# The first stage of a fused S4D, attention and FFN kernel: one q table swapped by transfers, turned weights read in PSUM, and h rearranged through DRAM

**Trace summary.** The page is one execution under the profiler, slowest core; times in us unless marked ns, Lnnn a source line. Parts: engine busy times, 40 slices in busy tenths (PEclk is TensorE's granted clock), DMA queues, the critical chain, the costliest instruction groups (busy, mean ns, idle before and its releaser), DMA issues.

```text
span 379.8 us, 6702 instructions; the slowest of 8 cores (374.4 to 379.8 us)
## 1 busy us (share of the span) xinstructions
PE 342.9 (90%) x2656; PEld 305.2 (80%) x2656; DVE 250.4 (66%) x384; ACT 211.3 (56%) x395; POOL 78.1 (21%) x98
## 2 busy tenths in 40 slices
PE   7673755699989999999999999999999999969996
PEld 6641654588989989989989989989989987758985
DVE  6959750842767856866865865874883867996512
ACT  3868830241767746755764863863873757734410
POOL 0700362000122302301301301301301312162000
PEclk9856589599999999999999999999999999998888
DMA  7900153727353473473463464364364444752003
GB/s 159 304 9 0 22 50 51 245 86 223 110 175 111 161 218 115 166 230 106 154 225 121 132 225 143 114 218 151 130 205 133 145 129 139 243 162 83 39 0 111
DMA packets 18607, 52.63 MB, mean 139 GB/s; under 512 B 4624, under 2 KB 6032, under 8 KB 18576
## 3 DMA queue, kind: packets, MB, share of 16 engines
q1 hardware_dynamic: 17808, 51.66, 44.1%
q0 software_dynamic: 768, 0.55, 1.1%
HBM read 50.08 MB, written 1.05 MB: 135 GB/s over the span
## 4 chain that ended last, share of the span: by engine, by line
PE 83%; DVE 7%; ACT 3%; issue 2%; SPq 2%; DMA 2%; POOL 0%; DVEq 0%
PE acc L726 12%; PE acc L728 12%; PE acc L727 12%; PE proj L726 11%; PE proj L727 11%; PE proj L728 11%; PE score L821 4%; DVE lt L343 2%; PE res L545 2%; PE turn L830 2%; SPq L234 2%; PE turn L726 1%; DMA decays<-in_decays 1%; PE turn L728 1%; PE turn L727 1%
## 5 line engine op out<-in xcount | busy, mean ns | idle before, releaser
L1043 DVE TENSOR_TENSOR wl<-raw,wh 128x1024 fp32r<-128x1024 f32 x87 | 107.3, 1247 | 24.2 <-ACT wh L907 24.1
L907 ACT ACTIVATE wh<-raw 128x1024 fp32r<-128x1024 f32 x88 | 91.6, 1057 | 35.3 <-PE acc L728 32.7
L726 PE MATMUL proj<-xh,wh 128*128 128x256 f32 x336 | 97.2, 289 | 0.0
L727 PE MATMUL proj<-xl,wh 128*128 128x256 f32 x336 | 94.8, 282 | 0.0
L728 PE MATMUL proj<-xh,wl 128*128 128x256 f32 x336 | 94.8, 282 | 0.0
L727 PEld LDWEIGHTS proj<-xl,wh 128*128 128x128 f32 x336 | 63.9, 190 | 0.4
L726 PEld LDWEIGHTS proj<-xh,wh 128*128 128x128 f32 x336 | 63.8, 190 | 0.4
L728 PEld LDWEIGHTS proj<-xh,wl 128*128 128x128 f32 x336 | 63.8, 190 | 0.0
L951 ACT ACTIVATE prob<-prob,stat 128x128 f32<-128x128 f32 x64 | 25.0, 391 | 53.9 <-DVE stat L1114 53.9
L689 POOL TENSOR_TENSOR rot<-rot,sin 128x256 f32<-128x256 f32 x40 | 32.5, 813 | 91.0 <-ACT rot L945 90.8
L726 PE MATMUL acc<-wh,oh 128*128 128x512 f32 x128 | 50.3, 393 | 0.0
(11 more groups left out here) (173 smaller groups left out, 491.6 us busy)
## 6 DMA issues: line engine op xcount, KB each, us to landing
raw<-in_stream SPq DMA_DIRECT2D x92, 512.0 KB, 4.4
out<-h SPq DMA_DIRECT2D x3, 256.0 KB, 2.0
h<-hx SPq DMA_DIRECT2D x16, 32.0 KB
h<-hx POOLq DMA_DIRECT2D x16, 32.0 KB, 4.5
bias<-in_bias SPq DMA_DIRECT2D x1, 512.0 KB, 5.3
steps<-in_steps SPq DMA_DIRECT2D x1, 448.0 KB, 5.3
out<-h SPq DMA_DIRECT2D x2, 128.0 KB, 1.9
decays<-in_decays SPq DMA_DIRECT2D x1, 160.0 KB, 3.8
```

Source lines behind the costliest of these rows:

```text
L726: mm(out, wah, bh, start=start, stop=False)
L727: mm(out, wah, bl, start=False, stop=False)
L907: nc.scalar.activation(dst, src, ACT.Copy).then_inc(done, 1)
L1043: v.tensor_tensor(dst, src, hi.bitcast(F32), ALU.subtract).then_inc(done, 1)
```

**Timings so far.**

| | us |
|---|---|
| measured, median of 3 | 379.48 (377.48 to 379.81) |
| profiled execution | 381.58 |
| its span on the slowest core | 379.8 |
| spans of the cores | 374.4 to 379.8 |
| TensorE busy in the span | 342.9 (90%) |
| VectorE / ScalarE / GpSimd busy | 250.4 / 211.3 / 78.1 |
| first copy of a chunk to `hx` starts | 42.38 |
| last copy of a chunk to `hx` starts | 57.27 |
| last transfer of h lands | 66.1 |
| mean granted TensorE clock, by core | 0.927 to 0.954 |

**Computes.**

```python
dtA = A * dt[:, None]                       # A complex, 128 x 64
Cc = Bc[None, :, :] * Cc * (jnp.exp(dtA) - 1.0) / A   # per sequence
V = jnp.exp(dtA[:, :, None] * jnp.arange(1024))
h = 2.0 * jnp.einsum('chn,hnl->chl', Cc, V).real      # 16 x 128 x 1024
h = h + attn(layernorm(h), wq, wk, wv, wo)            # 32 heads of 128, 8 KV heads
h = h + ffn_lora(layernorm(h), W, bias, A, Bf, coeffs, scales)
```

**Modification.**

- The q table's sines (`qsc` of both parts) are no longer computed twice. One table is computed, with minus the cosines in partitions 0 to 63 and the sines in 64 to 127 (by the offsets in `head`), and SyncE swaps the halves by transfers into the second table. The weights' signs and order are changed to fit.
- The weights are turned after the first pair of row jobs in place of the third (TURN_AT), and VectorE reads the turned weights in PSUM, without ScalarE's copy `pq`. All four left products are done before the first result.
- Each chunk of h is stored whole to a DRAM buffer and loaded back from it, both by SyncE; GpSimd issues none.
- The first four splits of attention weights on ScalarE come between the last copies of h; VectorE does four low parts there in place of three. TensorE's warming matmuls are placed anew.

```diff
 NPAIR = 3
-STEP_COLS = BANK + 2 * P
+STEP_COLS = BANK + P
 HEAD_COLS = NQ + 3 + 2 * NSTATE
...
 Q_JOB = QMAG_JOB + 2
-ROW_JOB = Q_JOB + 4
+ROW_JOB = Q_JOB + 2
 MAG_JOB = ROW_JOB + NCHK
 LEFTS = 2
-TURN_AT = 4
+TURN_AT = 0
 NMAG = 4
 RESULT_FROM, COPY_FROM = 4, 4
-EARLY_HIGH, EARLY_LOW = 4, 3
-WARM = (12, 10, 20)
+EARLY_SPLITS = 4
+WARM = (12, 10, 8, 4, 24)
 GAP = 3584
...
     weights = sb("weights", [P, 2, BPC, 2 * N])
-    pq = sb("pq", [P, 2, BPC, SEQ])
...
         cols_p = slice(0, BANK)
-        cols_c, cols_s = slice(BANK, BANK + P), slice(BANK + P, BANK + 2 * P)
-
-        def h_rows(k, gl):
-            s = k * CS + gl * S4
-            return kept.h[s:s + S4].rearrange("s c l -> s (c l)")
+        cols_q = slice(BANK, BANK + P)
+        pq = turn_ps[:].rearrange("q (i c s) -> q i c s", i=2, c=BPC)
...
+            for i in range(LEFTS):
+                sp.wait_ge(qsc_ready, i + 1)
+                for half in range(2):
+                    rows, others = slice(64 * half, 64 * half + 64), slice(64 - 64 * half, 128 - 64 * half)
+                    sp.dma_start(qsc[rows, 1, part(i)].rearrange("q s a -> q (s a)"),
+                                 qsc[others, 0, part(i)].rearrange("q s a -> q (s a)")).then_inc(q_swapped[i], 16)
+
+
+            def load(k):
+                sp.wait_ge(kept.h_out[k], 16)
+                s = slice(k * CS, (k + 1) * CS)
+                sp.dma_start(kept.h[s].rearrange("s c l -> s (c l)"),
+                             h_dram[s].rearrange("s ca p -> s (ca p)")).then_inc(kept.h_in, 16)
+
                 sp.wait_ge(h_read, k + 1)
-                for gl in range(CG // 2):
-                    sp.dma_start(h_rows(k, gl), hx[:, k, gl * NP:(gl + 1) * NP]).then_inc(kept.h_in, 16)
+                rows = h_dram[k * CS:(k + 1) * CS].rearrange("(g s) ca p -> (s ca) g p", s=S4)
+                sp.dma_start(rows, hx[:, k].rearrange("q (g p) -> q g p", p=NP)).then_inc(kept.h_out[k], 16)
+                if k >= 2:
+                    load(k - 2)
+            for k in range(NCHK - 2, NCHK):
+                load(k)
...
             link(v.copy_predicated(em, below[:], lim))
-            dve.wait_ge(job_read, Q_JOB + 2)
-            v.tensor_tensor(qsc[:, 0], qsc[:, 0], qmag[:], ALU.mult).then_inc(qsc_ready, 1)
-
...
             link(v.tensor_tensor(w4[:, 3], fr, channels(ei), ALU.mult))
-            for i, half in ((0, slice(0, N)), (1, slice(N, 2 * N))):
-                v.tensor_tensor(weights[:, i, :, half], w4[:, 0], w4[:, 1], ALU.subtract)
-            v.tensor_tensor(weights[:, 0, :, N:2 * N], w4[:, 2], w4[:, 3], ALU.add)
-            v.scalar_tensor_tensor(weights[:, 1, :, 0:N], w4[:, 2], -1.0, w4[:, 3],
-                                   ALU.mult, ALU.subtract).then_inc(weights_ready, 1)
-
-
-            dve.wait_ge(job_read, Q_JOB + 4)
-            v.tensor_tensor(qsc[:, 1], qsc[:, 1], qmag[:], ALU.mult).then_inc(qsc_ready, 1)
-            dve.wait_ge(qsc_ready, 2)
-
-
-            dve.wait_ge(w_copied, 1)
-            for part in range(LEFTS):
-                s = slice(part * SEQ // LEFTS, (part + 1) * SEQ // LEFTS)
-                for i in range(2):
-                    last = v.tensor_tensor(by_channel(lt[:, i, s]), per_step(1 - i, s), per_channel(i, s), ALU.mult)
-                last.then_inc(lt_ready, 1)
+            v.tensor_tensor(weights[:, 0, :, 0:N], w4[:, 0], w4[:, 1], ALU.subtract)
+            v.tensor_tensor(weights[:, 0, :, N:2 * N], w4[:, 1], w4[:, 0], ALU.subtract)
+            v.tensor_tensor(weights[:, 1, :, 0:N], w4[:, 2], w4[:, 3], ALU.add)
+            v.tensor_tensor(weights[:, 1, :, N:2 * N], w4[:, 2], w4[:, 3], ALU.add).then_inc(weights_ready, 1)
+
+
+            dve.wait_ge(job_read, Q_JOB + 2)
+            for i in range(LEFTS):
+                v.tensor_tensor(qsc[:, 0, part(i)], qsc[:, 0, part(i)], qmag[:, part(i)], ALU.mult).then_inc(qsc_ready, 1)
+            dve.wait_ge(qsc_ready, LEFTS)
+
+
+            dve.wait_ge(w_turned, 1)
+            for i in range(2):
+                for j in range(LEFTS):
+                    s = part(j)
+                    if i == 1:
+                        dve.wait_ge(q_swapped[j], 32)
+                    last = v.tensor_tensor(by_channel(lt[:, i, s]), per_step(i, s), per_channel(i, s), ALU.mult)
+                    if i == 1:
+                        last.then_inc(lt_ready, 1)
             for k in range(NCHK):
                 v.tensor_tensor(waves[:, k], mag[:, k % NMAG], waves[:, k], ALU.mult).then_inc(row_ready, 1)
-            for i in range(EARLY_LOW):
+            for i in range(EARLY_SPLITS):
                 dve.wait_ge(kept.w_hi, i + 1)
...
-            for k in range(NCHK):
-                pool.wait_ge(h_read, k + 1)
-                for gl in range(CG // 2, CG):
-                    pool.dma_start(h_rows(k, gl), hx[:, k, gl * NP:(gl + 1) * NP]).then_inc(kept.h_in_pool, 16)
-
...
             a(c1, c1, ACT.Sin, bias=half_pi, scale=-TWO_PI_LOW).then_inc(small_sin, 1)
-            for m in range(4):
-                n = Q_JOB + m
+            for n in range(Q_JOB, Q_JOB + 2):
                 act.wait_ge(job_ready, n + 1)
-                a(q_part(qsc[:, m // 2], m % 2), q_bank(n), ACT.Sin,
-                  scale=TWO_PI_LOW if m >= 2 else -TWO_PI_LOW).then_inc(job_read, 1)
+                a(q_part(qsc[:, 0], n % 2), q_bank(n), ACT.Sin, scale=TWO_PI_LOW).then_inc(job_read, 1)
             for k in range(NCHK):
...
                   scale=TWO_PI_LOW).then_inc(job_read, 1)
-                if k == TURN_AT:
-                    act.wait_ge(w_turned, 1)
-                    a(pq[:].rearrange("q i c s -> q (i c s)"), turn_ps[:], ACT.Copy).then_inc(w_copied, 1)
...
                 a(mag[:, k % NMAG], pair_ps[n % NPAIR][:].rearrange("q z x -> q (z x)"), ACT.Exp).then_inc(job_read, 1)
-                if k == NMAG - 1:
-
-                    act.wait_ge(lt_ready, LEFTS)
-                    for i in range(EARLY_HIGH):
-                        act.wait_ge(kept.raw_in[i], 16)
-                        a(kept.wh[:, i, :], raw[:, i, :], ACT.Copy).then_inc(kept.w_hi, 1)
                 if k >= COPY_FROM:
...
             a(kept.scratch[:], kept.ident[:, 0:1], ACT.Sqrt)
-            for k in range(NCHK - COPY_FROM, NCHK):
+            for i, k in enumerate(range(NCHK - COPY_FROM, NCHK)):
                 chunk_copy(k)
+                if i < EARLY_SPLITS:
+                    act.wait_ge(kept.raw_in[i], 16)
+                    a(kept.wh[:, i, :], raw[:, i, :], ACT.Copy).then_inc(kept.w_hi, 1)
...
-            def q_turns(m, cols):
-                n = Q_JOB + m
+            def q_turns():
+                n = Q_JOB
...
                         for j in range(4):
-                            last = mm(bank(n, j)[:, i * P:(i + 1) * P], turns[tile(j), i], x[tile(j), cols],
+                            last = mm(bank(n, j)[:, i * P:(i + 1) * P], turns[tile(j), i], x[tile(j), cols_q],
                                       start=False, stop=stop and i == NQ - 1)
...
                     for j in range(4):
-                        last = mm(bank(n, j)[:, i * P:(i + 1) * P], rates[tile(j), i], plus[tile(j), cols_c],
+                        last = mm(bank(n, j)[:, i * P:(i + 1) * P], rates[tile(j), i], plus[tile(j), cols_q],
                                   start=True, stop=True)
...
             def result(k):
-                pe.wait_ge(lt_ready, k * LEFTS // NCHK + 1)
+                pe.wait_ge(lt_ready, LEFTS)
                 pe.wait_ge(row_ready, k + 1)
...
             pe.wait_ge(steps_ready, 3)
-            q_turns(0, cols_s)
-            q_turns(2, cols_c)
+            q_turns()
             for k in range(0, NCHK, 2):
...
                 row_rates(k)
+                if k == 2:
+                    warm(WARM[2], kept.ident[:], res_ps[0][:, 0:P])
+                if k == 4:
+                    warm(WARM[3], kept.ident[:], res_ps[0][:, 0:P])
                 if k >= RESULT_FROM:
...
                 result(k)
-            warm(WARM[2], kept.ident[:], pair_ps[0][:, 0, 0:P])
+            warm(WARM[4], kept.ident[:], pair_ps[0][:, 0, 0:P])
...
         def _(sp):
-            sp.wait_ge(h_in, 16 * NCHK * CG // 2)
-            sp.wait_ge(kept.h_in_pool, 16 * NCHK * CG // 2)
+            sp.wait_ge(h_in, 16 * NCHK)
             sp.dma_start(bias[:], ins["bias"]).then_inc(bias_in, 16)
...
             dve.wait_ge(kept.in_const, 48)
-            dve.wait_ge(h_in, 16 * NCHK * CG // 2)
-            dve.wait_ge(kept.h_in_pool, 16 * NCHK * CG // 2)
+            dve.wait_ge(h_in, 16 * NCHK)
             statistics(0)
...
             x_low(0)
-            weights(3)
             partial_statistics(1, [1])
...
             steps[rows, r * NP:(r + 1) * NP] = np.arange(NP)
-            for c in (BANK, BANK + P):
-                steps[rows, c + r * NA:c + (r + 1) * NA] = NP * np.arange(NA)
-    steps[part == 16, 0:BANK] = 1
-    steps[part == 17, BANK:BANK + P] = 1
```

(21 more changed lines are left out.)

**After the run.** New time over old: 0.9862, so faster.

The changed kernel takes 373.83 us (median of 4 runs, 373.18 to 374.85); the kernel before, timed beside it, 379.64 us (377.48 to 379.84). The ratio is 0.9862, 95% interval 0.9825 to 0.9899: 1.4% faster.

The account below looks back on a forecast made before the run. The later TensorE work was taken to start when all of h has landed: 61 us in place of 66.1 us, 5 us earlier, with no later stage shrinking. That gave 374.5 us, range 368.5 to 380.5 us.

Parts of the forecast that it names:

- a shift of the moment at which h is there: After the first 66 us: TensorE work starts when all of h has landed, so the end moves by about as much.
- the left products: First stage, TensorE: four products, 8.90 us together, no longer wait until 28.7 us; end near 31 us, not 37.6 us.
- turning the weights earlier: ScalarE, ahead of the second pair of row jobs: the added wait gives back most of the 1.94 us of sines.
- the first stretch: Tables and products until the first chunk's copy, 42.4 us before: first copy near 38.4 us, last near 51 us.
- the second stretch: Rearrangement of h by transfers, until 66.1 us before: h now put at 61 us, 5 us earlier.
- a stream of 1 MB at 60 GB/s: Transfers of h: rows of 256 bytes stay, some 17 us from 38.4 us to about 56 us.
- a second hop: Transfers of h, after the stores: adds a landing (3.24 us) and a load, with h at 61 us.
- The rival that did not come: SyncE issuing h's stores alone, 2.64 us per quarter: h after 69 us, 383 us; slower by over 1% given 0.16.

Follow-up runs that it names:

- the repeat: The changed kernel itself, unaltered, run again beside the kernel before: 373.43 us against 379.56 us, ratio 0.9876 (0.9809 to 0.9942).

**Why the prediction was right, and where a step of it was not.**

**Main cause.** The first stage ends 5.5 us earlier (the layer norm's first statistic at 60.35 us in place of 65.89 us, mean of the eight cores), and the work behind it takes the same 310 us; the kernel is 5.8 us faster. On TensorE, which makes h by products of the tables, the 5.5 us fall into four parts (they add up within 0.2 us). The products behind the first chunk start 2.5 us earlier (43.13 us, now 40.66 us). The same 448 matmul records take 1.5 us less (9.43 us, now 7.88 us), because they run more at the higher of the clock's two levels: from 42 to 46 us of the slowest core the granted clock was 0.50 before and is 1.00 now. TensorE stands idle between them for 0.8 us less (4.96 us, now 4.13 us). And from the last copy of a chunk to the statistic it is 0.8 us less (8.34 us, now 7.51 us).

By what the change altered: with the old transfers of h put back into the changed kernel the statistic came at 63.02 us, so the table work, the moved splits of attention weights and the warming give 2.9 us by themselves. With only the new transfers, through DRAM, in the kernel before it came at 64.25 us, 1.6 us earlier. The two together give 1.0 us more than this sum, no more than two executions of the changed kernel differ by. With only the splits put back between the exponentials the statistic came 1.7 to 2.7 us later; the kernel's time did not resolve that. The table work by itself was not run alone.

**What held.** The prediction said that a shift of the moment at which h is there moves the end by about as much: 5.5 us became 5.8 us, and 6.5 us became 6.1 us in the repeat. It said that the left products, no longer waiting for a second q table and a copy of the weights, would end near 31 us: they ended at 30.65 us. It said that turning the weights earlier gives back most of the saved sines: ScalarE's last row sine ends at 31.07 us where it ended at 31.64 us, so of a pair of sines of 1.94 us only 0.6 us is left. h was put at 61 us; the statistic that follows it starts at 60.35 us in the mean, and on the slowest core, the one that the forecast's 66.1 us came from, h landed at 62.07 us. The forecast of 374.5 us stands beside 373.83 us.

**The step that missed in the first stretch.** The first copy of a chunk was put near 38.4 us and the last near 51 us; they came at 40.36 us and 52.84 us (40.14 and 53.83 us on the slowest core). The 57.7 us that the forecast gives for the last copy before is that copy's end; it starts at 57.27 us. What was mis-sized is the warming matmuls. The diff puts 12 of them, matmuls whose result nobody reads, among the jobs of the exponentials, and the sum had no term for them. They hold TensorE for 3.25 and 1.09 us in the chain, and ScalarE's fifth exponential waits 1.75 us for its job. With these 12 left out, the first copy came at 38.20 us and the last at 50.93 us, almost the forecast. The statistic then came at 57.81 us, 1.6 to 2.5 us earlier than with them, although the first chunk's products took 1.93 us at the lower clock in place of 1.10 us. What the 12 save is busy time of the products, 0.9 to 1.5 us over all eight chunks; even so the products of the last seven chunks start 1.9 to 2.0 us later with them than without. This points to a kernel without them as the better one, although the two were not timed side by side: it took 384.4 us where the kernel before took 392.64 us, a ratio of 0.9786 (0.9717 to 0.9855), against 0.9862 (0.9825 to 0.9899) for the changed kernel on another chip.

**The step that missed in the second stretch.** The prediction took the stores as a stream of 1 MB at 60 GB/s that ends near 56 us, and then a second hop. The transfers were not such a stream: on the way through DRAM the DMA engines moved 69 to 157 GB/s while h was copied (each byte twice), the stores kept up with the copies, and the last hop is one store and one load of 128 KB (3.77 and 4.04 us) behind the last copy at 53.83 us. The sum had 3.24 us for that store's landing and left under 2 us for the load. The end of the stage follows the last copy by 7.5 us; before it was 8.3 us. The two errors, a first stretch taken 1.8 us too short and a second too long, largely cancel in the 61 us. That this figure, and with it the 374.5 us, came so close is in part luck.

**The rival that did not come.** It was feared that SyncE, issuing rows of four former transfers at once, would need 2.64 us for each quarter, and that h would land after 69 us. It landed at 62.07 us on the slowest core, and a store of a whole chunk took SyncE 0.36 to 0.42 us there, each of the eight. The last store but one, and the load behind it:

```profile
52.53 0.36 SPq L248 DMA_DIRECT2D h_rows<-hx  x1
52.94 0.50 SPq L242 DMA_DIRECT2D h<-h_rows  x1
```

The 2.64 us was thus not the price of its rows.

**What TensorE's idle stretches are.** TensorE stands idle between the products with nothing that the profile shows to wait for: 5.0 us in the kernel before, 4.1 us in the changed one, 4.9 us in the changed one with the old transfers, 4.9 us in the changed one with only the splits put back, and 2.7 us with no transfer of h under way. So transfers of h lengthen these stretches, by 1.4 us in the changed kernel; but the sum does not tell the two ways apart, as it is 3.9 to 5.1 us in the kernels that go through DRAM and 4.9 to 5.0 us in the two with the old transfers. That it is the fetching of TensorE's instructions that waits is not shown by an experiment, but the traces say much for it. Between two idle stretches stand 127 matmul records with as many weight loads, and the instruction queue of the page moves 16 KB at a time.

```profile
q8 instruction: 21, 0.34, 0.4%
```

The Trainium skill, "Runtime: NRT & Kernel Launch", section "Instruction fetch mechanics", says that instructions are refilled by DMA in blocks of 16 KiB, 256 instructions each. The 0.34 MB in 21 packets and the 254 records between stalls agree with it.

The packets' places in the traces go further. Ahead of every product that ends an idle stretch of over 0.5 us, 132 of them in eight profiled executions, stands one such packet of its own. From its end to the product it is 1.4 us in the mean with no transfer of h under way, and 1.4 us in every kernel that sends h through DRAM. With the old transfers it is 1.9 us in the kernel before and 2.0 us in the changed kernel. So the old transfers do hold TensorE up longer after each block, by 0.5 to 0.6 us, while the sum of the idle time also depends on when each packet starts and how long it takes.

**Why the last copy moved by 2.0 us with the old transfers.** The idle stretches grew by 0.8 us; the products took 0.7 us more at a lower clock; and they started 0.6 us later, before any transfer of h could matter.

**Left open.** No run made the instructions fewer or the products longer, which would test the fetching. How much of the table work's share is the swap and how much the weights in PSUM was not separated either: with the splits back and the new transfers kept, what remains against the new transfers alone is 2.2 us for both and the warming together, and the warming by itself works against the gain.

**What to carry to other kernels.**

Where a stage ends in a layout change by transfers, look at what follows the last piece, not at the bytes of all: here a store and a load through DRAM (7.5 us behind the last copy) were no slower than direct transfers of short rows by two issuers (8.3 us), and TensorE resumed sooner after each block of its instructions (1.4 us in place of 1.9 to 2.0 us). Price every instruction that a diff adds to a busy in-order queue, warming included: 12 warming matmuls took back 1.6 to 2.5 us of the stage. Work that is off the path belongs behind the last piece that the next stage waits for, as the four splits here (1.7 to 2.7 us of the stage). Where busy time of the same matmuls changes between two kernels, look at the granted clock: 1.5 of the 5.5 us here are that.

**What the runs showed of the hardware that was not expected.**

Many short matmuls in a row (127 with 64 columns each in 1.99 us) were followed by idle stretches of 0.6 to 1.9 us even with no transfer of h under way, and of up to 3.9 us with them. Each stretch ended 1.4 us (mean) after a 16 KB packet of the instruction queue, and 1.9 to 2.0 us after it where direct transfers of 32 KB were under way. Those direct transfers, in rows of 256 bytes, kept SyncE up to 2.99 us in one issue on the slowest core, while a store of 128 KB in such rows to DRAM took it 0.36 to 0.42 us. With the first store held back until the last copy the stage took 15.8 us from there to the statistic, where it takes 6.8 to 7.5 us with the stores spread over the products; part of that is SyncE's own order, in which a store waits behind the load of an earlier chunk.
